# A new order of the pieces on four engines of an eight-core Mamba, FFN and attention kernel

## What was changed

No instruction is added or dropped; loads and stores keep their order. The lists of PE, ScalarE, VectorE and POOL are reordered, the banks of many PE pieces are other ones, and some pieces stand in another engine's list. Of the scan, `delta` of both sequences, one `dbu` more (5 for 4) and `prod` 4 and 7 of the first, 7 of the second sequence go from POOL to VectorE; `relu` of the second sequence and `sizes.1` go from ScalarE to VectorE; on ScalarE `ternary.0`, `sizes.2`, `ternary.1`, `ternary.2` and `qkv` come later among the `dA`, and `bcproj` comes behind `abs`. Of the second FFN's weights, `high2.0`, `low2.0` and `low2.2` go to VectorE.

```diff
--- before.py
+++ after.py
     "pe": """
-        0.P.xproj@0 0.P.bcproj@1 1.P.bcproj@3 1.P.xproj@1 0.P.dtproj@0 1.P.dtproj@1 0.S.scales.0@1 0.S.sum.0
-        0.S.scales.1@1 0.S.scales.2@0 0.S.sum.1 0.S.sum.2 0.S.sum.3 0.S.sum.4 0.S.sum.5 0.S.sum.6 0.S.sum.7
-        0.A.turn_in@0 1.S.sum.0 1.S.sum.1 0.A.turn.0@0 1.S.sum.2 0.A.ffn.0.0@0 1.S.sum.3 0.A.ffn.0.1@1
-        0.A.ffn.0.2@3 0.A.ffn.0.3@0 1.S.sum.4 0.A.ffn.0.4@3 0.A.ffn.0.5@1 1.S.sum.5 0.A.down.0.0.0@0
...
+        0.P.xproj@1 1.P.xproj@3 0.P.dtproj@1 0.P.bcproj@0 1.P.bcproj@0 1.P.dtproj@0 0.S.scales.0@3 0.S.sum.0
+        0.S.sum.1 0.S.scales.1@0 0.S.sum.2 0.S.sum.3 0.S.sum.4 0.S.sum.5 0.S.scales.2@3 0.S.sum.6 0.S.sum.7
+        0.A.turn_in@1 1.S.sum.0 0.A.turn.0@0 1.S.sum.1 0.A.ffn.0.0@3 1.S.sum.2 1.S.sum.3 0.A.ffn.0.1@0
+        0.A.ffn.0.2@1 0.A.ffn.0.3@3 0.A.ffn.0.4@0 0.A.ffn.0.5@1 1.S.sum.4 0.A.ffn.0.6@4 1.S.sum.5
...
     """,
     "act": """
-        0.P.bcproj 1.P.bcproj 0.P.xproj 0.P.abs 0.P.relu 0.P.exp 1.P.xproj 0.P.ln 1.P.abs 1.P.relu 0.S.dA.0
-        0.S.du 0.S.dA.1 0.S.dA.2 1.P.exp 0.S.ternary.0 1.P.ln 0.S.dA.3 0.S.dA.4 0.S.dA.5 0.S.dA.6
-        0.S.sizes.1 0.S.sizes.2 0.S.ternary.1 0.S.dA.7 0.S.dA.8 0.S.ternary.2 0.S.dA.9 0.S.dA.10 0.S.dA.11
-        0.S.dA.12 0.S.dA.13 0.S.dA.14 0.S.dA.15 1.S.dA.0 1.S.du 1.S.dA.1 0.S.qkv 1.S.dA.2 1.S.dA.3 1.S.dA.4
-        0.S.sum 1.S.dA.5 1.S.dA.6 1.S.dA.7 1.S.dA.8 0.A.turn.0 1.S.dA.9 1.S.dA.10 0.A.ffn.0.0 1.S.dA.11
-        1.S.dA.12 0.A.ffn.0.1 0.A.ffn.0.2 1.S.dA.13 1.S.dA.14 0.A.high.0 0.A.ffn.0.3 0.A.ffn.0.4 0.A.high.1
-        0.A.ffn.0.5 1.S.dA.15 0.A.ffn.0.6 0.A.high.2 0.A.ffn.0.7 0.A.high.3 1.S.sum 1.S.high2.0 0.B.turn.1
...
+        0.P.xproj 0.P.abs 0.P.bcproj 0.P.relu 1.P.bcproj 0.P.exp 0.P.ln 1.P.xproj 0.S.dA.0 0.S.dA.1 0.S.du
+        1.P.abs 0.S.dA.2 1.P.exp 1.P.ln 0.S.dA.3 0.S.dA.4 0.S.dA.5 0.S.dA.6 0.S.ternary.0 0.S.dA.7 0.S.dA.8
+        0.S.dA.9 0.S.dA.10 0.S.dA.11 0.S.dA.12 0.S.sizes.2 0.S.dA.13 0.S.dA.14 1.S.du 0.S.dA.15 1.S.dA.0
+        0.S.ternary.1 1.S.dA.1 1.S.dA.2 1.S.dA.3 0.S.sum 1.S.dA.4 0.S.ternary.2 1.S.dA.5 1.S.dA.6 1.S.dA.7
+        1.S.dA.8 0.A.turn.0 0.A.ffn.0.0 1.S.dA.9 1.S.dA.10 1.S.dA.11 0.A.ffn.0.1 0.A.ffn.0.2 1.S.dA.12
+        0.A.ffn.0.3 1.S.dA.13 0.A.high.0 0.A.ffn.0.4 0.S.qkv 1.S.dA.14 0.A.high.1 1.S.dA.15 0.A.ffn.0.5
+        0.A.ffn.0.6 0.A.ffn.0.7 0.A.high.2 1.S.sum 0.B.turn.1 1.A.turn.0 1.S.high2.1 0.B.k 1.A.ffn.0.0
...
     """,
     "dve": """
-        0.S.sizes.0 0.S.scales.0 0.S.dbu.0 0.S.state.0 0.S.state.1 0.S.state.2 0.S.state.3 0.S.scales.1
-        0.S.scales.2 0.S.dbu.2 0.S.state.4 0.S.state.5 0.S.state.6 0.S.state.7 0.S.dbu.4 0.S.state.8
-        0.S.state.9 0.S.state.10 0.S.state.11 0.S.state.12 0.S.state.13 0.S.dbu.7 0.S.state.14 0.S.state.15
-        0.S.low 1.S.dbu.0 1.S.state.0 1.S.state.1 1.S.state.2 1.S.state.3 0.A.norm.0 0.A.aggr.0 0.A.eps.0
-        1.S.dbu.2 1.S.state.4 1.S.state.5 0.A.apply.0 1.S.state.6 1.S.state.7 0.A.turn.0 1.S.dbu.4
-        1.S.state.8 1.S.state.9 0.A.ffn.0.0 0.A.gate.0.0 1.S.state.10 1.S.state.11 0.A.ffn.0.1 0.A.ffn.0.2
-        0.A.gate.0.1 0.A.gate.0.2 1.S.dbu.6 0.A.ffn.0.3 1.S.state.12 0.A.gate.0.3 0.A.ffn.0.4 1.S.state.13
-        0.A.gate.0.4 0.A.ffn.0.5 1.S.state.14 0.A.gate.0.5 1.S.state.15 0.A.ffn.0.6 0.A.ffn.0.7 0.A.gate.0.6
-        0.A.gate.0.7 0.A.low.2 0.A.low.3 0.A.down.0.0 0.A.down.0.1 0.A.norm.1 1.A.norm.0 0.A.aggr.1
-        1.A.aggr.0 0.A.eps.1 1.A.eps.0 0.A.apply.1 1.A.apply.0 0.B.turn.1 1.A.turn.0 0.B.k 1.A.ffn.0.0
-        1.A.ffn.0.1 1.A.gate.0.0 1.A.gate.0.1 1.A.ffn.0.2 1.A.ffn.0.3 1.A.gate.0.2 1.A.gate.0.3 1.A.ffn.0.4
...
+        0.S.delta 0.S.sizes.0 1.P.relu 0.S.sizes.1 0.S.scales.0 1.S.delta 0.S.state.0 0.S.dbu.1 0.S.state.1
+        0.S.state.2 0.S.state.3 0.S.dbu.2 0.S.state.4 0.S.state.5 0.S.state.6 0.S.state.7 0.S.dbu.4
+        0.S.state.8 0.S.dbu.5 0.S.state.9 0.S.dbu.6 0.S.prod.4 0.S.state.10 0.S.scales.1 0.S.state.11
+        0.S.state.12 0.S.state.13 0.S.state.14 0.S.state.15 0.S.scales.2 0.S.prod.7 1.S.dbu.0 1.S.state.0
+        1.S.state.1 1.S.state.2 1.S.state.3 0.A.norm.0 1.S.dbu.2 0.A.aggr.0 0.A.eps.0 1.S.state.4
+        1.S.state.5 0.A.apply.0 1.S.state.6 1.S.state.7 0.A.turn.0 1.S.dbu.4 1.S.state.8 0.A.ffn.0.0
+        0.A.gate.0.0 1.S.state.9 1.S.state.10 1.S.state.11 0.A.ffn.0.1 0.A.gate.0.1 0.A.ffn.0.2 1.S.dbu.6
+        0.A.gate.0.2 0.A.ffn.0.3 1.S.state.12 0.A.gate.0.3 1.S.state.13 1.S.state.14 0.A.ffn.0.4 0.A.ffn.0.5
+        0.A.gate.0.4 0.A.gate.0.5 1.S.state.15 0.A.ffn.0.6 1.S.prod.7 0.A.gate.0.6 0.A.ffn.0.7 0.A.gate.0.7
+        0.A.high.3 0.A.low.3 0.A.down.0.0 0.S.low 0.A.down.0.1 0.A.norm.1 0.A.aggr.1 0.A.eps.1 1.A.norm.0
+        1.A.aggr.0 1.A.eps.0 0.A.apply.1 1.A.apply.0 0.B.turn.1 1.S.high2.0 1.A.turn.0 1.S.low2.0 0.B.k
+        1.A.ffn.0.0 1.A.gate.0.0 1.A.ffn.0.1 1.A.gate.0.1 1.A.ffn.0.2 1.A.gate.0.2 1.A.ffn.0.3 1.A.gate.0.3
+        1.A.ffn.0.4 1.A.ffn.0.5 1.A.gate.0.4 1.A.gate.0.5 0.B.q 1.A.ffn.0.6 1.A.ffn.0.7 1.A.gate.0.6
+        0.B.score.0.0 1.A.gate.0.7 1.A.high.3 0.B.score.0.1 0.B.score.0.2 0.B.score.1.0 0.B.v 0.B.score.1.1
...
     """,
     "pool": """
-        0.S.delta 0.S.dbu.1 0.S.prod.0 1.S.delta 0.S.prod.1 0.S.dbu.3 0.S.prod.2 0.S.prod.3 0.S.dbu.5
-        0.S.dbu.6 0.S.prod.4 0.S.prod.5 0.S.prod.6 0.S.prod.7 1.S.dbu.1 1.S.prod.0 1.S.prod.1 0.A.norm.0
-        1.S.dbu.3 1.S.prod.2 1.S.prod.3 1.S.dbu.5 1.S.prod.4 1.S.prod.5 0.A.low.0 1.S.dbu.7 1.S.prod.6
-        0.A.low.1 1.S.prod.7 0.A.norm.1 1.A.norm.0 1.S.low2.0 1.S.low2.1 1.A.low.0 0.B.kx.0 1.A.low.2
-        0.B.kx.1 1.A.low.3 0.B.kx.2 0.B.kx.3 1.A.norm.1 1.S.low2.2 1.B.kx.0 1.B.kx.1 1.B.kx.2 1.B.kx.3
-        0.B.norm.2 0.C.hidden.0 0.C.hidden.1 1.B.norm.2 0.C.hidden.2 1.C.low.0 1.C.low.1 1.C.low.2 1.C.low.3
-        0.C.norm.3.0 0.C.norm.3.1 1.C.norm.3.0 1.C.norm.3.1
+        0.S.dbu.0 0.S.prod.0 0.S.prod.1 0.S.dbu.3 0.S.prod.2 0.S.prod.3 0.S.dbu.7 0.S.prod.5 0.S.prod.6
+        1.S.dbu.1 1.S.prod.0 1.S.prod.1 0.A.norm.0 1.S.dbu.3 1.S.prod.2 1.S.prod.3 1.S.dbu.5 1.S.prod.4
+        1.S.prod.5 1.S.dbu.7 0.A.low.0 1.S.prod.6 0.A.low.1 0.A.low.2 0.A.norm.1 1.A.norm.0 0.B.kx.0
+        1.A.low.0 0.B.kx.1 1.A.low.1 1.A.low.2 1.A.low.3 0.B.kx.2 0.B.kx.3 1.A.norm.1 1.B.kx.0 1.B.kx.1
+        1.B.kx.2 1.S.low2.1 1.B.kx.3 0.B.norm.2 0.C.hidden.0 0.C.low.1 1.B.norm.2 0.C.hidden.3 0.C.low.3
+        1.C.hidden.0 1.C.hidden.1 1.C.hidden.2 0.C.norm.3.0 0.C.norm.3.1 1.C.norm.3.0 1.C.norm.3.1
     """,
```

More of the change, by code:

```diff
@@ L46 @@
     "pe": """
-        0.P.xproj@0 0.P.bcproj@1 1.P.bcproj@3 1.P.xproj@1 0.P.dtproj@0 1.P.dtproj@1 0.S.scales.0@1 0.S.sum.0
-        0.S.scales.1@1 0.S.scales.2@0 0.S.sum.1 0.S.sum.2 0.S.sum.3 0.S.sum.4 0.S.sum.5 0.S.sum.6 0.S.sum.7
-        0.A.turn_in@0 1.S.sum.0 1.S.sum.1 0.A.turn.0@0 1.S.sum.2 0.A.ffn.0.0@0 1.S.sum.3 0.A.ffn.0.1@1
-        0.A.ffn.0.2@3 0.A.ffn.0.3@0 1.S.sum.4 0.A.ffn.0.4@3 0.A.ffn.0.5@1 1.S.sum.5 0.A.down.0.0.0@0
-        0.A.ffn.0.6@4 0.A.ffn.0.7@3 1.S.sum.6 0.A.down.0.0.1 1.S.sum.7 0.A.down.0.0.2 0.A.down.0.0.3
@@ new lines @@
+        0.S.sum.1 0.S.scales.1@0 0.S.sum.2 0.S.sum.3 0.S.sum.4 0.S.sum.5 0.S.scales.2@3 0.S.sum.6 0.S.sum.7
+        0.A.turn_in@1 1.S.sum.0 0.A.turn.0@0 1.S.sum.1 0.A.ffn.0.0@3 1.S.sum.2 1.S.sum.3 0.A.ffn.0.1@0
+        0.A.ffn.0.2@1 0.A.ffn.0.3@3 0.A.ffn.0.4@0 0.A.ffn.0.5@1 1.S.sum.4 0.A.ffn.0.6@4 1.S.sum.5
+        0.A.ffn.0.7@0 1.S.sum.6 0.A.down.0.0.0@1 0.A.down.0.0.1 1.S.sum.7 0.A.down.0.0.2 0.A.down.0.0.3
+        0.A.down.0.1.0@5 0.A.down.0.1.1 0.A.down.0.1.2 0.A.down.0.1.3 1.A.turn_in@5 0.B.turn.1@6
@@ new lines @@
+        1.A.turn.0@3 0.B.k@5 1.A.ffn.0.0@0 1.A.ffn.0.1@4 1.A.ffn.0.2@3 1.A.ffn.0.3@1 1.A.ffn.0.4@6
+        1.A.ffn.0.5@0 0.B.q@4 1.A.ffn.0.6@1 0.B.v@3 1.A.ffn.0.7@5 1.A.down.0.0.0@6 0.B.score.0.0@7
+        0.B.score.0.1@0 1.A.down.0.0.1 0.B.score.0.2@4 0.B.score.1.0@1 1.A.down.0.0.2 0.B.score.1.1@5
+        1.A.down.0.0.3 1.A.down.0.1.0@0 1.A.down.0.1.1 1.A.down.0.1.2 0.B.score.1.2@4 1.A.down.0.1.3
+        0.B.ptrans.0.0@7 0.B.score.2.0@6 0.B.ptrans.0.1@5 0.B.ptrans.0.2@1 0.B.score.2.1@7 0.B.ptrans.1.0@0
@@ new lines @@
+        0.B.ptrans.1.1@3 0.B.score.2.2@1 0.B.ptrans.1.2@5 1.B.turn.1@6 0.B.score.3.0@4 0.B.pv.0@0 0.B.rd.0@3
+        1.B.k@6 0.B.score.3.1@5 0.B.score.3.2@7 1.B.q@4 0.B.ptrans.2.0@1 0.B.ptrans.2.1@5 0.B.ptrans.2.2@6
+        0.B.ptrans.3.0@5 1.B.v@0 0.B.ptrans.3.1@3 1.B.score.0.0@4 0.B.ptrans.3.2@7 1.B.score.0.1@6
+        1.B.score.0.2@1 0.B.rd.1@5 1.B.score.1.0@7 0.B.pv.1@3 1.B.score.1.1@4 1.B.score.1.2@5 0.B.out_proj@3
+        1.B.ptrans.0.0@6 1.B.score.2.0@1 1.B.ptrans.0.1@3 1.B.ptrans.0.2@7 1.B.score.2.1@0 1.B.ptrans.1.0@5
@@ new lines @@
+        1.B.score.2.2@4 1.B.ptrans.1.1@6 1.B.score.3.0@7 1.B.ptrans.1.2@1 0.C.turn.2@3 1.B.ptrans.2.0@0
+        1.B.score.3.1@5 1.B.pv.0@6 0.C.ffn.1.0@3 1.B.ptrans.2.1@1 1.B.ptrans.2.2@4 1.B.score.3.2@7
+        0.C.ffn.1.1@5 0.C.ffn.1.2@0 1.B.rd.0@3 1.B.ptrans.3.0@1 1.B.ptrans.3.1@4 1.B.ptrans.3.2@7
```

(23 more changed lines are left out.)

34 lines of the change are left out of this document (18 added, 16 removed).

## What the kernel has to compute

```python
# x: (16, 256, 256) float32
x = layernorm(x + selective_scan(x))     # d_inner 256, 16 states: h = exp(delta*A)*h + delta*u*B ; y = sum_n h*C + u*D
x = layernorm(x + ternary_ffn(x))        # 256 -> 1024 -> 256, weights clip(round(w/mean|w|), -1, 1) * mean|w|, silu(up)*gate
x = layernorm(x + window_attention(x))   # 16 heads of 16, chunks of 64, each sees its own and the chunk before
x = layernorm(x + ffn(x))                # 256 -> 1024 -> 256, silu(gate)*up
```

## Baseline

| | |
|---|---|
| time, median of 3 | 211.45 us |
| the profiled execution's own time | 211.41 us |
| its span (slowest core; cores 203.6 to 209.7) | 209.7 us |
| busy: PE, DVE, ACT, POOL | 164.0, 137.5, 129.0, 118.3 us |
| first dbu of the scan starts (DVE) | 21.90 us |
| DVE busy in 20 to 40, 40 to 60, 60 to 80, 80 to 100 us | 10.66, 17.20, 18.75, 16.15 us |
| ACT busy in 20 to 40, 40 to 60 us | 19.93, 15.30 us |
| POOL busy in 40 to 60, 60 to 80, 80 to 100 us | 18.84, 18.47, 14.09 us |
| PE busy in 100 to 120, 120 to 140 us | 15.96, 19.80 us |

### Profiler output for the unedited kernel

The page is one execution under the profiler, slowest core; times in us unless marked ns, Lnnn a source line. Parts: engine busy times, 40 slices in busy tenths (PEclk is TensorE's granted clock), DMA queues, the critical chain, the costliest instruction groups (busy, mean ns, idle before and its releaser), DMA issues.

```text
span 209.7 us, 3113 instructions; the slowest of 8 cores (203.6 to 209.7 us)
## 1 busy us (share of the span) xinstructions
PE 164.0 (78%) x1014; PEld 123.0 (59%) x1014; DVE 137.5 (66%) x262; ACT 129.0 (61%) x328; POOL 118.3 (56%) x83
## 2 busy tenths in 40 slices
...
GB/s 138 207 183 173 266 225 31 125 148 180 207 148 137 166 124 72 116 383 153 0 3 0 0 6 0 0 3 0 0 3 2 0 3 0 3 2 0 3 0 100
DMA packets 10528, 17.36 MB, mean 83 GB/s; under 512 B 1360, under 2 KB 5136, under 8 KB 10512
## 3 DMA queue, kind: packets, MB, share of 16 engines
...
## 4 chain that ended last, share of the span: by engine, by line
PE 44%; POOL 16%; DVE 9%; issue 8%; ACT 4%; DMA 2%; POOLq 0%; SPq 0%; DVEq 0%; ACTq 0%
PE ps L1025 19%; PE ps L1111 7%; PE ps L1158 5%; POOL hs L482 4%; POOL hs L492 4%; POOL th L492 4%; POOL th L482 3%; PE ps L1183 3%; PE ps L1145 3%; PE ps L1147 2%; PE ps L1146 2%; DMA bs<-bc_rows 2%; DVE hs L482 2%; DVE hs L862 1%; DVE stats L873 1%
## 5 line engine op out<-in xcount | busy, mean ns | idle before, releaser
L1049 PE MATMUL ps<-hs,ident 128*128 128x512 f32 x48 | 31.5, 796 | 16.8 <-POOL hs L492 16.8
L730 ACT ACTIVATE ps<-delta,A_neg 128x255 f32<-128x255 f32 x64 | 27.1, 464 | 12.1 <-DVE hs L862 11.4
L862 DVE TENSOR_TENSOR_SCAN hs<-ps,hs 128x512 f32<-128x512 f32 x24 | 28.4, 1213 | 5.2 <-ACT ps L730 3.4
L1049 PEld LDWEIGHTS ps<-hs,ident 128*128 128x128 f32 x48 | 10.8, 243 | 30.1 <-issue 17.4
L801 ACT ACTIVATE P<-ps,nb 128x128 f32<-128x128 f32 (+1 forms) x64 | 24.4, 416 | 1.5 <-DVE nb L965 1.5
L535 POOL TENSOR_TENSOR Kx<-k_parts,head 128x1024 fp32r<-128x1024 f32 x8 | 15.1, 1891 | 9.3 <-PE ps L1147 8.9
L492 POOL TENSOR_TENSOR hs<-hs,cs 128x1024 f32<-128x1024 f32 x8 | 18.9, 2359 | 0.9 <-POOL hs L492 0.5
L913 DVE SCALAR_TENSOR_TENSOR th<-th,ps 128x256 f32<-128x256 f32 x32 | 13.1, 415 | 7.8 <-ACT gate L759 6.6
L1158 PE MATMUL ps<-ident,P 128*128 128x128 f32 x96 | 13.6, 288 | 2.2 <-ACT P L801 2.2
L965 DVE TENSOR_REDUCE nb<-ps 128x2 f32<-128x384 f32 (+1 forms) x24 | 13.6, 595 | 2.2 <-PE ps L1147 2.0
L677 POOL TENSOR_TENSOR rstd<-var_eps,half_neg 128x2 f32<-128x2 f32 (+1 forms) x10 | 6.4, 650 | 14.9 <-DVE var_eps L885 14.7
...
## 6 DMA issues: line engine op xcount, KB each, us to landing
...
```

Source lines behind the costliest of these rows:

```text
L730: last = act.activation(dA[g % len(dA)][:, h, 1:], delta[j][:, h, 1:], ACT.Exp, scale=A_neg[:, h, i:i + 1])
L862: dve.tensor_tensor_scan(flat, dA[(j * NS + i) % len(dA)].rearrange("p h t -> p (h t)"), flat, 0.0, ALU.mult, ALU.add).then_inc(scn.sem, 1)
L1049: last = nc.tensor.matmul(bankY[:], ident[:], hs_slots[(j * NP + n) % STATES][:, m] .rearrange("p h t -> p (h t)"), start=n == 0 and m == ...
```

## On the chip

Run time went down by 3.4%.

The kernel takes 204.01 us (median of 4 runs, 203.49 to 205.28) against 211.45 us before (median of 3): a ratio of 0.966, 95% interval 0.960 to 0.972. It is faster by 3.4%. The profiled execution took 203.49 us; its slowest core spans 201.7 us. Times and ratios are of executions in the fast state alone, as in the slow one the cores of a die show a lower granted clock and take longer; only the profile of the kernel with the changed lists up to the end of the scan alone is of a slow one.

The account below looks back on a forecast made before the run. The prediction took the scan (ScalarE's weight sizes, then POOL and VectorE) as the bound up to 94.31 us and PE behind it. A scan ending 7 us earlier, less one for blocking, and nothing behind gave 205.5 us, range 200.5 to 211.

Parts of the forecast that it names:

- Scales and preparation no longer hold VectorE, and POOL is relieved: In the scan: VectorE no longer stands still until 36.47 us, and POOL gives up 9.4 us of products, nearly all on the chain.
- VectorE work 62 us: In the scan: VectorE is the limit for 62 us, with scans 38.8, dbu and prods 14.8, norm and FFN 8 us.
- The scan starts at 25 us, because the B rows arrive later: Start of the scan: the copy of the B rows now stands behind abs, so the first scan starts at 25 us.
- forecast 7 us earlier: End of the scan: it would come at 87 us instead of 94.31 us, 7 us earlier.
- PE has the same work behind the scan, so I count no gain there: Behind the scan: PE is the limit, 18.96 us busy of 20, with the same work before and after, so no gain.
- The 1 us taken off for lists that block each other: From the 7 us gain in the scan, one us is taken off for places where the engines' lists block each other.
- the danger named: Prods on VectorE wait for POOL's and hold scans; weight splits delay PE's turned inputs; the 7 us are lost, time 212 us.
- the forecast of 6 us: Whole kernel: the scan ends 7 us earlier, less one us for blocking lists, with no gain behind the scan.

## Review

### Why the prediction was right in the time and wrong in two of its steps

The forecast was 205.5 us (200.5 to 211) and faster; the kernel takes 204.0 us against 211.5. The main cause of the gain is double. Ahead of the attention VectorE stands still less in the scan (3.5 us instead of 12.1 on the profiled cores), so it ends earlier: with the changed lists up to the end of the scan alone the kernel took 206.0 us (205.0 and 206.9). Behind it, q of the second sequence is made early enough that PE no longer waits 2.2 us for probabilities and then runs at half clock: with the changed lists behind the scan alone it took 207.8 us, and moving that one piece, q, back behind four groups of transposes made the changed kernel 5.4 us slower, 209.4 us. The two gains, 5.3 us (3.6 to 7.0) and 3.6 us, add up to the 7.4 us measured within their uncertainty.

- **Scales and preparation no longer hold VectorE, and POOL is relieved: right.** The forecast let VectorE work 62 us between the first scan and the last sums, as the limit. On the profiled core that stretch was 62.9 us (28.79 to 91.69) with VectorE busy 59.4, where before it was 71.2 us (23.16 to 94.31) with VectorE busy 59.1. Which of the two moves does it was not asked in the forecast, and both have a part. Relieving POOL alone gave 210.6 us, because VectorE still stood at the scales until 35.3 us. With POOL's pieces put back and all else as changed the kernel took 206.4 us: counted from the first scan, the first sequence's part kept 5.8 of its 7.2 us (40.5 us before, 33.3 after, 34.7 here), and the second sequence's part lost its 1.7 us. The preparation was also moved alone, but in a poor order of its own (216.9 us), so its worth alone is not shown.
- **The scan starts at 25 us, because the B rows arrive later: mis-sized, and VectorE's own list ahead of it was left out.** The first scan started at 28.8 us on the profiled core, one of the latest, and at 26.0 us on the mean of the cores (21.0 before). The rows do come later, but POOL's first dbu had ended 0.5 to 2.4 us before the first scan on every core; VectorE came to the scan only behind both `delta`, two `sizes`, `relu` and the first scales, 9.7 us nearly without a gap on the profiled core. The forecast counted three prods and a dbu as VectorE's new work and put no price on the two `delta`, the `relu` and the `sizes` that it was also given. With the projections' order of before put back and the rows copied out first, the changed kernel took 200.6 us, so the order of the first stage cost the change 3.4 us. The late start is the main reason why the last sums of the scan, forecast 7 us earlier, came only 2.6 us earlier on the profiled cores (91.69 against 94.31) and the turn behind them 4.2 us on average.
- **PE has the same work behind the scan, so I count no gain there: failed.** The stretch became 3.9 us shorter. The work is the same, but not its price. PE's 2.2 us of waiting for ScalarE's probabilities stood in the page before as the idle time of the transposes on L1158, on an engine busy 78% of the time, and a wait there is paid twice: at a granted clock of 0.51 from 145.0 to 148.2 us the pieces behind it took twice their time, at least 1.5 us more. With only the lists behind the scan changed, the wait was gone and the stretch 3.2 us shorter.
- **The 1 us taken off for lists that block each other, and the danger named (prods on VectorE wait for POOL's, weight splits delay the turned inputs):** the danger did not come, and the 1 us was too small. Between the first scan and the last sums VectorE stood still 3.5 us, 1.6 of them for a dbu of POOL and 1.2 for a scale, which the lower busy time (59.4 us for the forecast 62) made good; none of its waits was that of a prod for POOL, and PE's waits for the split inputs fell from 1.4 to 0.4 us. That such blocking is a real danger is shown by the order with the preparation alone moved, in which a scale placed behind a sum that needs POOL made VectorE stand for 4.9 us and the kernel took 216.9 us.

The two wrong steps had opposite signs and nearly cancelled, which is luck: the forecast of 6 us and the measured 7.4 us agree better than their parts do.

The theory that POOL is the slow place for products rests on rows: the same product of 128x1024 takes 2.36 us on POOL and 1.21 us on VectorE, a ratio of 1.95. The page "GPSIMD Engine Reference" of the Trainium skill (section "Elementwise — side-by-side cycle accounting") gives 1.96 for an addition of this kind; the trace agrees.
